# A dense part beside a mixture of experts: when the routed experts' weights are loaded, split and put back during the shared stage

### What is the reference?

```python
E, TOPK, H, I, NSH = (8, 2, 256, 640, 2)
logits = xt @ w_router.T                         # T x 8
scores = sigmoid(logits)
topk_w, topk_i = top_k(scores, TOPK)             # two experts a token
topk_w = topk_w / sum(topk_w)
...
expert_out = (silu(xt @ wg[e].T) * (xt @ wu[e].T)) @ wd[e].T     # for the chosen e
out = sum over the two chosen e of topk_w * expert_out
sgate = silu(xt @ sg[j].T); sup = xt @ su[j].T   # two shared experts, all tokens
out = out + sum_j (sgate * sup) @ sd[j].T
```

### What was edited?

Two raw routed experts are loaded at the beginning of the second half (into places 2 and 0); the second shared expert is loaded behind them, into `ahead_of[0]`, once the first one staged there has been split. The high half of the second routed expert goes to that same room, so its first part waits until both shared experts are split (`wl_ready`). The order of the experts is 4, 5, 6, 1, 7, 0, 2, 3 in place of 4, 5, 6, 7, 1, 0, 2, 3, and their places change with it: the fourth one goes into place 1, where the first shared expert was, and isn't stored. The first part is split in pass (0,1) in place of (0,2), and passes (0,3), (1,2) and (1,3) split 5, 4 and 4 parts where they split 6, 6 and 2.

```diff
-        stage = [ahead_of[0], whole[0]]
+        stage = [ahead_of[0], ahead_of[0]]
...
-        ORDER = (4, 5, 6, 7, 1, 0, 2, 3)
-        PAIR = (2, 0, 2, 0, 1, 2, 0, 3)
-        STORED = 4
-        SPLITS = (((0,), (), (1,), ()), ((2, 3), (4,), (5, 6), (7,)), ((8, 9), (10,), (11, 12), (13,)),
-                  ((14, 15), (16,), (17, 18), (19,)), ((20, 21), (22,), (23, 24), (25,)), ((26,), (27,), (), ()))
+        ORDER = (4, 5, 6, 1, 7, 0, 2, 3)
+        PAIR = (2, 0, 2, 1, 0, 2, 0, 3)
+        STORED = (0, 1, 2, 4)
+        SPLITS = (((1,), (), (2,), ()), ((3, 4), (5,), (6,), (7,)), ((8, 9), (10,), (11, 12), (13,)),
+                  ((14, 15), (16,), (17, 18), (19,)), ((20,), (21,), (22,), (23,)), ((24,), (25,), (26,), (27,)))
...
             def saved(j):
                 for i in range(4):
-                    sp_.wait_ge(part_saved[PAIR[j] // 2][i], 16 * (j // 2 + 1))
-
+                    sp_.wait_ge(part_saved[PAIR[j] // 2][i], 16 * sum(PAIR[x] == PAIR[j] for x in STORED if x <= j))
+
+            load_whole(0)
+            load_whole(1)
+            sp_.wait_ge(wl_ready, PIECES)
             sp_.dma_start(stage[1][:], experts_d[NE + 1]).then_inc(stage_loaded[1], 16)
-            load_whole(0)
             sp_.wait_ge(numbers_ready, 5)
             sp_.dma_start(slot_row.rearrange("(p s) o -> p (s o)", p=P), no_row[:]).then_inc(rows_filled, 16)
-            sp_.wait_ge(wl_ready, NSH * PIECES)
-            load_whole(1)
             save(0, 0, 4)
-            save(1, 0, 2)
             saved(0)
             load_whole(2)
-            save(1, 2, 4)
+            save(1, 0, 4)
+            sp_.wait_ge(down_step, CH * IT)
+            load_whole(3)
             saved(1)
-            load_whole(3)
-            sp_.wait_ge(down_step, CH * IT)
             load_whole(4)
             sp_.wait_ge(rows_sent, 16 * TOPK * TILES)
             sp_.dma_start(rows_f[:], slot_row.rearrange("(p s) o -> p (s o)", p=P)).then_inc(ring_loaded, 16)
             save(2, 0, 4)
-            save(3, 0, 2)
             saved(2)
             load_whole(5)
-            save(3, 2, 4)
-            saved(3)
+            save(4, 0, 4)
+            saved(4)
             load_whole(6)
             sp_.wait_ge(down_step, NSH * CH * IT)
             load_whole(7)
...
             def part_high_of(j, i):
 
                 raw, high, _ = part(j, i)
+                if j == 1:
+                    act.wait_ge(wl_ready, NSH * PIECES)
                 act.wait_ge(whole_loaded[PAIR[j]], 16 * PAIR[:j + 1].count(PAIR[j]))
                 act.activation(high, raw, ACT.Copy).then_inc(part_high, 1)
...
             shared_and_split(0, 0, first=True)
-            shared_and_split(0, 1)
+            shared_and_split(0, 1, ((), (), (), (0,)))
...
             gated(0, 1, 4)
+            part_low_of(0, 0)
             name_places()
```

### What did one profiled run look like?

One profiled execution on the slowest core, in us unless ns is written; L12 is line 12 of the kernel. 1 busy time (PEld: TensorE's weight loads), 2 busy tenths in 40 slices (PEclk: granted clock), 3 DMA queues, 4 the chain that ended last, 5 costly groups with the idle time before them and its releaser, 6 DMA issues.

```text
span 725.7 us, 12948 instructions
## 1 busy us (share of the span) xinstructions
PE 638.9 (88%) x3844; PEld 551.9 (76%) x3845; DVE 433.9 (60%) x871; ACT 328.7 (45%) x696; POOL 211.2 (29%) x251
## 2 busy tenths in 40 slices
PE   3969989988989869999979999999999999999920
PEld 2647868877877758788858888799898989899920
DVE  6757888887877648777637764543433433344425
ACT  3655674673693242245445452533443334334411
POOL 2024154245236310057600100332332333233213
PEclk9989999999999859999999999999999999999975
DMA  6200000000000032003989702215225163411146
GB/s 221 109 1 1 8 15 9 9 9 14 7 7 15 16 123 110 1 2 114 403 335 404 280 0 68 85 43 197 100 65 238 43 254 117 186 43 43 30 139 222
DMA packets 23230, 74.17 MB, mean 102 GB/s; under 512 B 4320, under 2 KB 14560, under 8 KB 21280
## 3 DMA queue, kind: packets, MB, share of 16 engines
q1 hardware_dynamic: 18432, 63.55, 23.2%
q0 software_dynamic: 4768, 10.25, 4.5%
HBM read 48.72 MB, written 25.07 MB: 102 GB/s over the span
## 4 chain that ended last, share of the span: by engine, by line
PE 65%; DVE 12%; DMA 10%; ACT 7%; issue 4%; DVEq 0%; SPq 0%; ACTq 0%; POOL 0%
PE bank L1319 16%; PE bank L1321 15%; PE bank L1320 15%; DMA chosen_y<-ry,slot_rows 5%; PE bank L1437 3%; PE bank L1643 2%; DMA whole<-experts_dram 2%; PE bank L1428 2%; DVE gate L1054 2%; DMA split_d<-ring 2%; DVE hl L1056 2%; PE bank L1420 2%; ACT hh L707 2%; PE bank L1412 2%; DVE res L1312 1%
## 5 line engine op out<-in xcount | busy, mean ns | idle before, releaser
L503 POOL DMA_INDIRECT pair<-xn_d,slot_token x39 | 37.8, 969 | 180.5 <-PE bank L1617 130.4
L1319 PE MATMUL bank<-ring,xsh 128*128 x234 | 87.2, 372 | 2.4 <-DVE xsl L1253 1.8
L1321 PE MATMUL bank<-ring,xsl 128*128 x234 | 83.6, 357 | 0.0
L1320 PE MATMUL bank<-ring,xsh 128*128 x234 | 83.5, 357 | 0.0
L1267 DVE TENSOR_TENSOR rh<-rg,bank 128x256 f32<-128x256 f32 (+1 forms) x117 | 43.3, 375 | 56.4 <-ACT rg L754 56.2
L754 ACT ACTIVATE rg<-bank 128x256 f32<-128x256 f32 (+1 forms) x117 | 40.0, 352 | 78.3 <-PE bank L1321 78.3
L1257 DVE TENSOR_TENSOR rhl<-bank,rhh 128x512 fp32r<-128x512 f32 x39 | 26.9, 691 | 70.5 <-ACT rhh L759 70.5
L1319 PE MATMUL bank<-x2h,ring 128*128 (+1 forms) x160 | 64.3, 402 | 1.9 <-DVE ring L1194 1.7
L1320 PE MATMUL bank<-x2l,ring 128*128 (+1 forms) x160 | 63.6, 398 | 0.0
L1321 PE MATMUL bank<-x2h,ring 128*128 (+1 forms) x160 | 63.6, 398 | 0.0
L508 POOL DMA_INDIRECT chosen_y<-ry,slot_rows x39 | 39.8, 1021 | 79.5 <-ACT ry L769 79.5
(11 more groups left out here) (253 smaller groups left out, 1727.1 us busy)
## 6 DMA issues: line engine op xcount, KB each, us to landing
whole<-experts_dram SPq DMA_DIRECT2D x9, 1920.0 KB, 8.4
split_d<-ring SPq DMA_DIRECT2D x16, 960.0 KB, 11.7
ring<-split_d SPq DMA_DIRECT2D x4, 3840.0 KB, 12.6
picked<-chosen_y SPq DMA_DIRECT2D x16, 256.0 KB, 5.3
xn_d<-xn SPq DMA_DIRECT2D x16, 128.0 KB, 1.7
out_dram<-res SPq DMA_DIRECT2D x8, 256.0 KB, 3.8
ahead_of<-experts_dram SPq DMA_DIRECT2D x1, 1920.0 KB, 7.5
res<-u_dram SPq DMA_DIRECT2D x1, 1536.0 KB, 9.2
```

Of the source, the lines that this page charges most:

```text
L503: pool.indirect_dma_start(xs[:, n % 2, :], None, xn2_d, bass.IndirectOffsetOnAxis(ap=slot_token[:, n:n + 1], axis=0)).then_inc(xs_loaded[n ...
L1319: pe.matmul(out, ah, bh, start=start, stop=False)
L1320: pe.matmul(out, ah, bl, start=False, stop=False)
L1321: return pe.matmul(out, al, bh, start=False, stop=stop)
```

### What were the times without the change?

| | before |
|---|---|
| time, median of 3 runs | 726.69 us (726.49 to 727.76) |
| the profiled execution's own time | 727.48 us |
| its span | 725.7 us |
| PE busy, DVE busy, ACT busy | 638.9, 433.9, 328.7 us |
| chain that ended last, by line | `chosen_y<-ry` DMA 5%, `whole<-experts_dram` DMA 2%, `split_d<-ring` DMA 2% |
| `whole<-experts_dram`, 1920 KB each, x9 | 8.4 us to landing (median) |
| `split_d<-ring`, 960 KB each, x16 | 11.7 us to landing (median) |
| granted TensorE clock, mean | 0.954 |

### What happened to the run time?

Run time went down by 0.67%.

The changed kernel takes 723.52 us (median of 11 runs, 720.58 to 726.05) against 727.76 us for the kernel before in the same runs (724.85 to 730.76). The ratio is 0.9933, with a 95% interval of 0.9911 to 0.9954: faster by 0.67%, some 4.9 us. The profiled execution took 722.28 us, its span 720.5 us.

The account below looks back on a forecast made before the run. The prediction took TensorE to set the pace in the shared stage, running dry twice behind late expert loads. Its terms, -6.7 + 1.15 = -5.55 us, gave about 721.2 us, range 719.2 to 724.4 us.

Parts of the forecast that it names:

- Two waits of TensorE and the clock's fall behind the second: Pass (1,0), shared stage: waits of 2.21 and 2.93 us and about 1.6 us of clock loss go, 6.7 us removed.
- the tight one: Load for part 12, wanted at about 372 us, startable near 361 us behind up to four stores: about on time.
- One low part: VectorE, change from pass (0,1) to (0,2): 1.15 us added in full, where TensorE already waits 0.81 us.
- The parts moved into the last pass: Pass (1,3): the parts moved there find idle time on both engines; no cost in the sum.
- The routed stage: The stage was predicted unchanged, with no term in the sum.
- The way to the slower side: Later loads queue behind bunched stores; parts 12 and 20 stall ScalarE 5 us or more, clock drops: about 729 us; slower 0.04.

### Why was the prediction right, and where a term was missing?

The main cause of the gain: before, ScalarE twice reached a split of a routed expert ahead of the landing of its load (it stood for 2.88 and 3.62 us), the next tile's silu waited behind that split, and TensorE ran dry for 2.21 and 2.93 us, with a fall of the clock behind the second. The change starts the loads earlier, and both waits are gone. Two runs bear this out. The kernel before with only its splits made later, the loads untouched, came to a ratio of 0.9918 to the kernel before, with both waits gone: so the loss lay in splits that stood ahead of their loads. The changed kernel with only the second expert's load put back came to 1.0039, with ScalarE standing for 5.70 us, TensorE for 3.43 us, and the clock down again: so the change needs that load early. That stall lay one pass earlier than the two of before, which did not come back. That the earlier third and fourth loads ended those two is read from the trace of the changed kernel, where they went out at 349.56 and 360.18 us in place of 355.27 and 370.19 us. The Trainium skill ("TensorE: Matmul & The Clock Gate", the table at its head) lists ScalarE's queue as a strict FIFO; the trace of that last run agrees, as the silu started at 346.28 us, only as the split that began at 345.37 us and took 1.00 us was ending.

- Two waits of TensorE and the clock's fall behind the second, together 6.7 us, were to go. Right. With the change, but its one added piece of VectorE work made later, the shared stage was 142.26 us against 148.88 us before: 6.6 us less. (The shared stage is measured here and below from TensorE's first down product behind the counting of tokens to its last shared down product.) The fall was priced at 1.6 us from two stretches; with the stretch ahead of them, at a clock of 0.96, it is 1.7 us.
- The fourth expert's load was called the tight one, expected about on time. Right: ScalarE waited 0.86 us for it, and TensorE shows no wait there.
- One low part (a subtraction that makes the low half of a split) of 1.15 us on VectorE, ahead of the additions that TensorE waits for at the start of pass (0,2), the third of the shared stage's eight, was to come through in full on a wait of 0.81 us. The wait did become 1.98 us. But a term was missing from the sum: behind this longer wait the granted clock fell to 0.66 and 0.50, which cost another 1.7 us. With the low part moved later, the wait was 0.84 us, the clock stayed at 1.00 and the shared stage was 2.35 us shorter; with this part of the change alone on the kernel before, the wait was 1.97 us, the clock fell, and the kernel was slower by a ratio of 1.0040. So the cost by the traces was 1.2 + 1.7 = 2.9 us and not 1.15 us, and the shared stage gained 4.27 us, not 5.55 us. (Removed were 2.21 + 2.93 + 1.70 = 6.84 us, which less 2.9 us gives 3.9 us; the rest of the 4.27 us isn't placed.) The prediction had priced such a fall behind the wait that it removed, and did not ask whether the wait that it lengthened would bring one.
- The parts moved into the last pass were to find idle time. Right: no new wait of TensorE shows in that pass, and the one at the stage's end was 0.61 us in both traces.
- The routed stage was called unchanged. Its code is, but in the two traces it took 1.4 us more after the change (249.84 us against 248.47 us from the last shared down product to the end of the last matmul). The difference is TensorE's wait for VectorE's low part of the transposed rows, 5.8 us against 4.5 us. That wait is not bound to the change: in four further kernels with the same code there it was 5.1 to 6.8 us, and the two longest, 6.8 and 6.4 us, were in kernels whose loads are those of before. Why it varies isn't shown.
- The way to the slower side (later loads queueing behind the stores until two splits stall for 5 us or more) did not come about. A stall of that size came only with the second expert's load put back, and then the time was on the slower side.

The time, 723.52 us, lies 2.3 us above the forecast, but the kernel before also took 727.76 us in those runs and not 726.69 us. Of the ratio's 4.9 us, the traces place 4.27 us in the shared stage. By 2.44 us more, the profiled run after was ahead at the start of that stretch. These come with the granted clock, which was 0.91 and 0.94 from 252 to 256 us where it had been 0.50 before, and so ahead of the first instruction that the change touches (a load issued at 263.91 us). Over the six profiled kernels the stretch began at 295.62 to 300.74 us: up to 296.34 us in the three that make the low part ahead of pass (0,2), and from 298.78 us in the other three. That work comes only later, and whether the grouping is more than chance isn't shown.

### What carries over to other kernels?

Where an engine works in order and serves both the main pipeline and a side job that waits for a load, the side job's wait becomes the pipeline's; put the side job behind the landing, by an earlier load or a later place in the queue, and ask how much the tile has to spare. The split behind the wait counts too: before the change, 2.35 us of waiting and a split of 1.01 us on ScalarE cost TensorE nothing, and 2.88 us of waiting and two splits of 1.90 us together cost it 2.21 us. When a wait of TensorE is lengthened, price the granted clock behind it as well as the wait. Compare two traces between marks that enclose the change, not by their spans.

### What did the runs show of the hardware that was not expected?

A wait of TensorE of about two microseconds was followed, in several places, by a fall of the granted clock that cost nearly as much again, and each fall cost about the same: 1.7 us behind waits of 1.97, 1.98, 1.99, 2.45, 2.93 and 3.43 us. The length of the wait alone doesn't decide it. At pass (0,2), waits of 0.81 and 0.84 us brought no fall in the three kernels that had them, and waits of 1.97, 1.98 and 1.99 us did in all three that had those. But in pass (1,0) the wait of 2.21 us before the change was followed by a clock of 1.00, as was one of 1.97 us in the kernel before with only the added VectorE work, while one of 2.45 us in that kernel was followed by 0.80 and 0.50. Two stretches of the kernel before show both cases, the first behind the wait of 2.21 us, the second where the fall behind the wait of 2.93 us begins:

```profile
370.00:372.00 2.00, 2.00 (x15) 1.91 (x16) 2.00 (x3) 0.53 (x2) 0.00 (x0) 1.00 0.66 123
...
380.00:382.00 2.00, 0.55 (x4) 0.56 (x5) 1.30 (x3) 1.96 (x3) 0.00 (x0) 0.96 1.01 238
```

The three kernels with the long wait at pass (0,2) are also the three whose clock rose between 252 and 272 us, where in the other three it stayed at 0.50, and each kernel was traced once. So that the longer wait brings the fall there is borne out three times in three, but it isn't proved. The Trainium skill ("TensorE: Matmul & The Clock Gate", Part 1) gives two levels of this clock, 1.2 and 2.4 GHz; the stretches at 0.50 and 1.00 are these two, and a 0.66 over two microseconds is then a mixture of both.
